# A language-model tower on one core: the last search steps three iterations later, the end positions stored behind the first table store

## The edit

`prepare(n)` does in iteration n what it did in n-3: the wait for the gathered keys and the first search step come in iteration 3, the end positions in 7, the scatter indices in 14. GpSimd's scatters are tied to iterations from 15 on (`SC0=FINAL+1`). SyncE's store and load of the end positions move into its loop of stores, behind the store of the first eight columns of the table (j=0). The operations themselves are the same.

```diff
-FINAL=11
+LATER=3; FINAL=11+LATER
@@ SyncE
-            sp.wait_ge(s_eps,1)
-            with nc.allow_non_contiguous_dma(reason="node order"):
-                sp.dma_start(ep_d[1:M+1].rearrange("(t q) -> q t",q=P),endp[:,:]).then_inc(s_ep,16)
-                sp.wait_ge(s_ep,32)
-                sp.dma_start(startp[:,:],ep_d[0:M].rearrange("(t q) -> q t",q=P)).then_inc(s_epl,16)
+            def ends_out():
+
+                sp.wait_ge(s_eps,1)
+                with nc.allow_non_contiguous_dma(reason="node order"):
+                    sp.dma_start(ep_d[1:M+1].rearrange("(t q) -> q t",q=P),endp[:,:]).then_inc(s_ep,16)
+                    sp.wait_ge(s_ep,32)
+                    sp.dma_start(startp[:,:],ep_d[0:M].rearrange("(t q) -> q t",q=P)).then_inc(s_epl,16)
@@
                     sp.wait_ge(s_gtm,j+1)
                     sp.dma_start(t4[:,8*j:8*j+8,:],nodeG[:,8*j:8*j+8,:]).then_inc(s_tst,16)
+                    if j==0: ends_out()
@@ VectorE
-            def prepare(i):
-
+            def prepare(n):
+
+                i=n-LATER
                 ki=K[0].bitcast(I32); kd=K[1].bitcast(I32)
                 if i==0: dve.wait_ge(s_l3,16*NT)
-                if i<4: below(NT//2+16*i,16,64,land3[:,16*i:16*i+16,:],land3[:,16*i:16*i+16,:],r3)
+                if 0<=i<4: below(NT//2+16*i,16,64,land3[:,16*i:16*i+16,:],land3[:,16*i:16*i+16,:],r3)
                 if i==4:
                     lk(V.tensor_scalar(r2[:,:],r2[:,:],64.0,None,ALU.mult))
@@
-                if i==FINAL:
+                if n==FINAL:
                     dve.wait_ge(s_epl,16)
```

## The program it belongs to

```python
h = _L0_tok_ref(x, ...)                                  # (64, 256, 64) = 16384 tokens of 64
h = h + _L0_attn_ref(_layernorm(h), ...)                 # recurrent scan
h = h + _L0_ffn_ref(_layernorm(h), ...)                  # 8 experts, top 2
h = h + _L1_attn_ref(_layernorm(h), ...)                 # windows of 64 tokens, 8 heads
h = h + _L1_ffn_ref(_layernorm(h), ..., edge_index)      # below

# _L1_ffn_ref: M = 16384 nodes, 262144 edges and M self loops
hg = (x_flat @ W_gat).reshape(M, 4, 4)
a_src = (hg * att_src).sum(-1); a_dst = (hg * att_dst).sum(-1)
e = leaky_relu(a_src[src] + a_dst[dst], 0.2)
ee = exp(e - segment_max(e, dst)[dst])
alpha = ee / segment_sum(ee, dst)[dst]
agg = segment_sum(hg[src] * alpha, dst) + b_gat
scores = layernorm(agg).reshape(M, 4, 4).mean(1)         # routes the 4 experts, top 2
```

## Where the time went without the edit

| | |
|---|---|
| time, median of 3 | 5379.52 us (5376.63 to 5381.87) |
| profiled execution: time, span | 5382.57 us, 5380.8 us |
| busy, share of the span | PE 46%, DVE 42%, ACT 23%, POOL 48% |
| last gather of block keys (L385) starts | 1777.93 us |
| attention's loop, first to last addition to `h_res` (L1353) | 1785.7 to 2388.5 us |
| scatters of terms (L391), first and last start | 2062.0, 2433.2 us |
| gathers for the edges (L399), first and last start | 2435.8, 5120.1 us |
| one iteration of the loop late in it | 17.2 us, granted clock 1.00 |

### One profiled run, no edit

The page is one execution under the profiler, slowest core; times in us unless marked ns, Lnnn a source line. Parts: engine busy times, 40 slices in busy tenths (PEclk is TensorE's granted clock), DMA queues, the critical chain, the costliest instruction groups (busy, mean ns, idle before and its releaser), DMA issues. The chain is left out here.

```text
span 5380.8 us, 70859 instructions
## 1 busy us (share of the span) xinstructions
PE 2494.7 (46%) x28363; PEld 1883.8 (35%) x28363; DVE 2277.2 (42%) x4952; ACT 1263.7 (23%) x2853; POOL 2596.9 (48%) x2593
## 2 busy tenths in 40 slices
PE   5888888975998689984231121211212112100000
PEld 5778888874223477872121010110101101000000
DVE  8877666678566567861111011110111101111037
ACT  2444444342454346651000000000000000000000
POOL 0000000000735102337777777777777777777764
PEclk8899999995999779985555555555555555555555
DMA  1033333230987140002111111111111111111124
GB/s 33 6 41 41 41 41 41 41 41 20 197 194 186 6 9 11 12 17 59 25 39 31 21 31 19 31 31 21 31 19 31 31 21 31 19 29 21 16 52 122
DMA packets 319289, 230.07 MB, mean 43 GB/s; under 512 B 177822, under 2 KB 268751, under 8 KB 316687
## 3 DMA queue, kind: packets, MB, share of 16 engines
q1 hardware_dynamic: 215374, 179.40, 16.4%
q0 software_dynamic: 82016, 33.49, 6.4%
q10 hardware_dynamic: 21632, 13.63, 1.0%
HBM read 153.62 MB, written 72.71 MB: 42 GB/s over the span
## 5 line engine op out<-in xcount | busy, mean ns | idle before, releaser
L411 PE MATMUL bank<-arena 64*64 64x64 f32 (+13 forms) x26246 | 2237.6, 286 | 2082.2 <-DVE arena L1368 1017.9
L411 PEld LDWEIGHTS bank<-arena 64*64 64x64 f32 (+5 forms) x26246 | 1649.9, 164 | 2673.9 <-DVE arena L1368 1041.5
L399 POOL DMA_INDIRECT arena<-node_table,arena x2048 | 2061.4, 1007 | 624.1 <-issue 624.1
L1379 DVE COPY arena<-arena 128x4 f32<-128x4 f32 x32 | 5.8, 182 | 2230.0 <-DMA arena<-node_table,arena 2230.0
L929 ACT ACTIVATE arena<-arena 128x512 f32<-128x512 f32 x32 | 20.1, 629 | 2459.9 <-DVE arena L1387 2459.9
L376 POOL MEMSET arena<- 128x256 f32 x1 | 0.3, 317 | 1202.2 <-DVE h_res L1100 1202.2
L391 POOL DMA_INDIRECT edge_dst_terms<-arena,start_idx x128 | 126.7, 990 | 528.7 <-DVE h_res L1353 381.2
L411 PE MATMUL bank<-ident,arena 128*128 128x128 f32 (+2 forms) x2048 | 262.6, 292 | 81.3 <-DVE arena L1350 43.4
L411 PEld LDWEIGHTS bank<-ident,arena 128*128 128x128 f32 (+2 forms) x2048 | 228.3, 169 | 99.2 <-DVE arena L1350 44.7
L1250 DVE TENSOR_TENSOR arena<-arena 128x512 f32<-128x512 f32 x256 | 171.9, 691 | 140.6 <-DMA arena<-gate_rows 99.3
L380 POOL DMA_INDIRECT arena<-row_pivots,pivot_row_idx x128 | 133.6, 1043 | 176.0 <-DVE pivot_row_idx L1209 127.1
(11 more groups left out here) (365 smaller groups left out, 2661.7 us busy)
## 6 DMA issues: line engine op xcount, KB each, us to landing
arena<-gate_rows SPq DMA_DIRECT2D x256, 256.0 KB, 9.1
arena<-node_table,arena POOLq DMA_INDIRECT x2048, 2.4
sums_sorted<-arena SPq DMA_DIRECT2D x32, 768.0 KB, 3.4
expert_out<-arena SPq DMA_DIRECT2D x64, 256.0 KB, 4.0
arena<-expert_out SPq DMA_DIRECT2D x16, 1024.0 KB, 5.7
sort_exchange<-arena SPq DMA_DIRECT2D x14, 1024.0 KB, 4.4
arena<-in_x_dram ACTq DMA_DIRECT2D x36, 256.0 KB, 3.9
edge_dst_terms<-arena SPq DMA_DIRECT2D x1, 4096.0 KB, 14.8
```

Of the source, the lines that this page charges most:

```text
L399: G.indirect_dma_start(out=rch[:,j%NB,c,:],out_offset=None,in_=tbl, in_offset=bass.IndirectOffsetOnAxis(ap=gidx[:,j*CW+c:j*CW+c+1],axis=0) ...
L411: mm=lambda o,a,b,st=True,sp_=True: nc.tensor.matmul(o,a,b,start=st,stop=sp_,skip_group_check=True)
```

## Expected

GpSimd's back-to-back gathers set the end, but their scatters wait for the attention's loop, so shortening it shortens the kernel. Terms -34 - 3 + 20 + 3 + 1 + 2 = -11, taken as -17: 5362 us, range 5344 to 5376.

## Measured

New time over old: 0.9988, so close to no change.

Over 40 executions of each, the changed kernel took 5374.31 us (5357.95 to 5381.05) against 5379.27 us (5368.95 to 5390.67): a ratio of 0.9988, 95% interval 0.9983 to 0.9993; by the medians it is 5 us faster.

What follows compares the result with a forecast made beforehand.

Steps and rivals of the forecast that it cites:

- The wait for the gathered keys vanishes whole: First search step, moved from iteration 0 to 3: VectorE's 33.87 us wait for gathered keys goes entirely, -34 us.
- a slow iteration behind it: The iteration after the old wait, 21 us at clock 0.61, returns to 18 us at full clock: -3 us.
- The round trip now stalls the copy of iteration 8: End positions issued in iteration 7 hold SyncE's queue; iteration 8's copy needs the store behind, one 18 us iteration covering 53.6.
- It costs +20 us over the old place: End positions' round trip: about 35 us in its new place against some 15 in the old, +20 us.
- +3 for the clock behind the stall: After the new idle stretch at the round trip, the clock will be low again: +3 us.
- The steps fall in fuller iterations: Search steps moved to later, fuller iterations of the loop: an estimated +2 us.
- A little more than the sum of -11: Whole kernel: instruction delays and slack in old slow iterations also count against the old placement, so -17 us expected.
- the likeliest class: Whole kernel: faster by over 0.2%, given a chance of 0.70.
- GpSimd's slack absorbs the later scatters: End of the loop: scatters tied to later iterations catch up within 2.39 and 1.08 us of slack, costing 0 to 1 us.

## Review

### Why the prediction was nearly right, and what it mis-sized

The main cause of the small gain, 5 us: in the traces the later search steps took 47 us away at the front of the loop, but some 20 us came back in the iterations where they now lie, as TensorE's clock fell there. By the medians the shift alone gave 19 us (5353.2 to 5334.3 us, both kernels with the end positions stored in rows of 512 bytes, which takes the round trip out of the way). Of these 19 us the new place of the round trip, the end positions' way to DRAM and back, took 14: the round trip cost 26 us in its old place and 40 in its new one.

- *The wait for the gathered keys vanishes whole, -34 us, and a slow iteration behind it, -3.* The wait went as foretold: 33.87 us before, none after. The slow iterations were worth more, some 13 us: in the loop's first three iterations the trace shows -47 us, as all three now take 17.2 us at full clock, and the steps that lay in them are gone from there too.
- *The round trip now stalls the copy of iteration 8, because a group already waits behind it.* Right, and the copy that was named is the one that stood: ScalarE waited 31.61 us there for the store, where 4.12 us had been. That this idle time was on the path was shown by issuing one more store ahead of the round trip: the wait fell to 12.17 us and the time by 25 us; with the round trip cut to some 4 us the time fell by 40 us.
- *It costs +20 us over the old place (35 for 15), and +3 for the clock behind the stall.* Both places cost more than that, and the difference was 14 us. The old place cost 26 us, though ScalarE's direct wait for the store there was 4.12 us: iterations 4, 5 and 6 took 21.2, 32.8 and 27.4 us, and with the round trip out of the way 18.0, 17.3 and 24.3. In iteration 5 TensorE itself stood in the midst of its matmuls, 2.15 and 4.68 us, where the profile shows nothing that it waited for ("issue"), and its clock was 0.63. ScalarE waited 5.82 and 5.54 us for it. First the rows of the kernel before; last TensorE's row, in that kernel with rows of 512 bytes, of the 80 matmuls in which the second pause lay (36 ahead of it, 44 behind it), which there ran through:

```profile
1892.56 0.26 ACT L913 COPY arena<-bank 64x128 f32<-64x128 f32 x1 [5.82 <-PE bank L411]
...
1904.42 7.95 PE L411 MATMUL bank<-arena 65*64 65x64 f32 x44 [4.68 <-issue]
1905.58 0.42 ACT L906 COPY arena<-bank 64x64 f32<-64x64 f32 x2 [5.54 <-PE bank L411]
...
1882.00:1914.00 32.00, 25.05 (x203) 20.80 (x203) 14.43 (x35) 12.29 (x36) 0.00 (x0) 0.63 1.42 4
```

```profile
1881.95 6.82 PE L413 MATMUL bank<-arena 65*64 65x64 f32 x80
```

  The DMA engines were full of one-word transfers at that time (1.42 in the DMA column), though from 1901 to 1906 us, where most of the second pause lies, they were down to 0.29. Why TensorE stood was not tried and stays open.
- *The steps fall in fuller iterations: +2 us.* This is the step that failed. From VectorE's reciprocal in iteration 12 to that in 15 the loop took 66.5 us in place of 51.7, +14.8; with the round trip out of the way in both kernels the stretch from 9 to 15 became 21 us longer. Not VectorE's time does it, but TensorE's clock: with a step of 1.22 us repeated in six iterations that had run at 1.00, four of them fell to 0.72 or 0.73 on average and took 24 to 25 us in place of 17.2, and the kernel became 19 us slower for 7.3 us of work. That was tried in iterations 16 to 21; for 9 to 14 the same is read from their clock, 0.72 to 0.79 in the slow ones. The -3 us for one recovered iteration and +3 us for the stretch behind the stall counted the clock only next to long waits, while it also falls where nobody waits long. The Trainium skill says in "TensorE: Matmul & The Clock Gate", section "What's actually happening", that the default state is throttled and that activity releases it. The trace agrees as far as it goes: the clock was 0.62 in the 33 us of the stall, with TensorE busy for 3 us of them, and 1.00 for 276 us on end in the undisturbed loop.
- *A little more than the sum of -11, so -17 us.* The reason given for it, that the old placement cost more than counted, was true by 11 us (26 for 15), but the new place cost 5 us more too, and the shift's hidden price of some 20 us was larger. The shift with its clock was forecast at -34 us and gave -19; the round trip with the clock behind it was forecast at +23 us and took +14. These two misses point opposite ways, so that the time lies inside the range of 5344 to 5376 us owes something to luck. Measured: -5 us by the medians, 0.12% by the ratio, on the forecast side, but the likeliest class (over 0.2%, at 0.70) did not come.
- *GpSimd's slack absorbs the later scatters, 0 to 1 us.* Right: it still waited 0.74 us for the second to last group of terms.

What stays open: how many iterations lose the clock for a given set of steps. A shift of two iterations in place of three, with the cheap round trip, was 9 us slower with overlapping intervals; in its trace nine iterations took over 22 us in place of seven.

### What to carry to other kernels

When work is moved to take a wait away, follow every queue that moves with it: the same round trip costs by how many iterations stand between its issue and the first engine that needs what lies behind it, and here one store put ahead of it was worth five times the whole change. Look first at the transfer itself: written as 128 rows of 512 bytes in place of 16384 words, it held SyncE for 4.1 us in its new place and ScalarE no longer waited for the store behind it, and with the shift the kernel took 5334 us. And in a loop whose TensorE is nearly always busy, price an added operation of another engine by the clock it may cost, here 7 us in four iterations of six, and not by its own 1.22 us.

### What the runs showed of the hardware

- SyncE waited 36.2 us (changed kernel) and 41.2 us (kernel before) for a store of 16384 words of 4 bytes from 128 partitions; for the same 64 KB in rows of 512 bytes it waited 1.4 and 2.3 us. The Trainium skill's page "DMA: Bandwidth & Descriptors", section "Rules for kernel authors", says that a last dimension which is not contiguous lowers to one descriptor per element, and to rearrange it. The trace agrees: from 1860 to 1940 us the kernel before moved 32832 packets under 512 bytes, and the changed kernel with rows of 512 bytes 2149.
- While SyncE waited for that store of single words in the kernel before, TensorE stood 2.15 and 4.68 us in the midst of its matmuls with nothing in the profile to wait for; with rows of 512 bytes the 80 matmuls in which the second pause lay ran through in 6.82 us. The cause is open.
- One VectorE operation of 1.22 us in an iteration of 17.2 us was enough to bring the granted clock of four of six iterations from 1.00 (2.4 GHz) down to 0.72 or 0.73 on average; in the first of them it was 0.50 (1.2 GHz) for 12 us on end, though TensorE was busy all that time. The other two iterations kept 1.00, and so did the first one without the operation.
